# Convolution fed from the grams' transposed features, its loops written out, and the first lot's norm, router and splits set between its later tiles

### What is the reference?

```python
x = x + conv0(ln_c(x))            # ln_c: normalise over the 256 channels of each position
t = tokens(x)                     # 2048 tokens x 256 channels
t = t + moe0(ln_t(t))             # softmax router, 8 of 16 experts, silu(g) * u, width 192
x = image(t)
x = x + moe1(ln_c(x))             # 2 of 8 experts, gelu(x w1) * (x w3), width 256
t = tokens(x)
t = t + moe2(ln_t(t))             # 2 of 8 experts and a shared one, gelu, width 1024

def conv0(feature):               # feature: 8 images, 256 channels, 16 x 16
    norm = sqrt(sum(feature * feature, over channels))
    fn = feature / max(norm, 1e-12)
    fp = pad(fn, 2 on each side)
    sims = [sum(fp[:, :, r:16 + r, cc:16 + cc] * fn, over channels)
            for cc in range(5) for r in range(5)]
    x = concatenate([feature, stack(sims)])          # 256 + 25 rows
    return relu(einsum('bihw,oi->bohw', x, conv_w) + conv_b)
```

### What does the change do?

The gram stage keeps each transposed image in f32 (`fnT32`, one more ScalarE eviction for each image), and the convolution's own channels are multiplied from it, so that the second normalisation, transpose and copy of each tile are gone. Since these rows have unit length, ScalarE multiplies the product by the row's length (`length`) as it takes it out of PSUM, and the correlation part, now a product of its own beside it in the bank, is added on VectorE. Four PSUM banks and four buffers hold tiles in place of two. The correlation rows are taken out of PSUM in two halves, each as its products are done, and are no longer copied tile by tile. The register loops of these two stages are written out. Five of the eight weight looks stand ahead of the first residual, three between tiles 7 and 10; the norm of lot 0, its rows, logits, scales and softmax stand between the residuals of tiles 4 to 15, and the norm of the other 12 tiles behind the last residual. TensorE waits for all 16 residuals before its first gate and up product. The unused function `router` goes.

```diff
-        conv_w = spare[:, 0:KC * C].rearrange("p (k n) -> p k n", k=KC)
-        vol_w = spare[0:OFFSETS + 1, KC * C:(KC + 1) * C]
+        conv_weights = R[:, n_scratch + TOKENS // 8 * 9:n_scratch + TOKENS // 2 * 3]
+        conv_w = conv_weights[:, 0:KC * C].rearrange("p (k n) -> p k n", k=KC)
+        vol_w = conv_weights[0:OFFSETS + 1, KC * C:(KC + 1) * C]
...
-        volT = carve(o, TOKENS); o += TOKENS
+        volT = carve(n_scratch + TOKENS // 2 * 3, TOKENS); o += TOKENS
+        fnT32 = carve(n_scratch + TOKENS // 2 * 5, KC * TOKENS).rearrange("p (b k n) -> p b k n", b=IMAGES, k=KC)
         fn2 = carve(o, 4 * C).rearrange("p (b i c) -> p b i c", b=2, i=2); o += 4 * C
-        volcur = carve(o, 2 * P)[0:32].rearrange("p (b n) -> p b n", b=2)
+
+        conv_own = fn2.rearrange("p b i c -> p (b i) c")
...
+        length = var
...
-            link(pool.memset(volcur, 1.0))
+            link(pool.memset(volT[0:32], 1.0))
...
-            def image(b, p, first=False):
+            nc.scalar.activation(lt[1][:], lt[3][:], ACT.Sqrt, scale=float(C)).then_inc(std_ok, 1)
+
+            def image(b, p):
                 act.wait_ge(fnT_ok, b + 1)
-                if not first:
+                nc.scalar.activation(fnT32[:, b], ps[:, 4 + 2 * p, :].rearrange("p (k n) -> p k n", k=KC), ACT.Copy)
+                if b >= 2:
                     act.wait_ge(gram_ok, b - 1)
                 nc.scalar.activation(padT[:, p, 0, :, PAD * COLS:(PAD + ROWS) * COLS],
                                      ps[:, 4 + 2 * p, :].rearrange("p (k n) -> p k n", k=KC), ACT.Copy, scale=FEATURE_SCALE).then_inc(pad_high, 1)
 
-            for b in range(2):
-                image(b, b, True)
-            with act.Fori(1, IMAGES // 2) as m:
-                for p in range(2):
-                    image(m * 2 + p, p)
-            act.wait_ge(vol_ok, 1)
+            for b in range(IMAGES):
+                image(b, b % 2)
             for half in range(2):
+                act.wait_ge(vol_ok, half + 1)
                 n = QUERIES // 2
                 src = ps[0:OFFSETS, 2 * half:2 * half + 2, :].rearrange("k b (q g) -> k (b q) g", g=GROUPS)
                 nc.scalar.activation(volT[0:OFFSETS].rearrange("k (g q) -> k q g", q=QUERIES)[:, n * half:n * (half + 1), :], src,
                                      ACT.Copy, scale=1 / FEATURE_SCALE).then_inc(vol_out, 1)
-            act.wait_ge(vol_out, 2)
-
-            def feature_T(t, b, first=False):
-                if not first:
-                    act.wait_ge(conv_ok, t - 1)
-                nc.scalar.activation(volcur[0:OFFSETS, b], volT[0:OFFSETS, bass.ts(t, P)], ACT.Copy)
-                act.wait_ge(fT_ok, t + 1)
-                nc.scalar.activation(hT[:, b, 0:KC, :], ps[:, 4 + 2 * b, 0:KC * P].rearrange("p (k n) -> p k n", k=KC), ACT.Copy).then_inc(fT_out, 1)
-
-            for t in range(2):
-                feature_T(t, t, True)
-            with act.Fori(1, TILES // 2) as m:
-                for b in range(2):
-                    feature_T(m * 2 + b, b)
-
-
-            std()
+            def own_part(t):
+
+                act.wait_ge(conv_ok, t + 1)
+                if t >= 4:
+                    act.wait_ge(x1_ok, t - 3)
+                nc.scalar.activation(conv_own[:, t % 4], ps[:, t % 4, 0:C], ACT.Copy, scale=length[:, t:t + 1]).then_inc(own_ok, 1)
+
+            def root(i, lo, hi, turn):
+
+                nc.scalar.activation(lt[3][:, 0:1], scaled_eps[:, 0:1], ACT.Sqrt)
+                act.wait_ge(moments_ok, turn)
+                nc.scalar.activation(lt[0][:, lo:hi], moments[:, lo:hi, 1], ACT.Sqrt, scale=1 / TOKEN_SCALE ** 2, bias=scaled_eps[:, i:i + 1]).then_inc(root_ok, 1)
...
-            act.wait_ge(conv_ok, TILES)
+            for t in range(LOT + 1):
+                own_part(t)
+            root(1, 0, LOT, 1)
+            own_part(5)
             for t in range(2):
                 rows_hi(0, t)
+            own_part(6)
+            own_part(7)
             for t in range(LOT):
                 rows_home(0, t, xnT[:, 0, :, :, t * P:(t + 1) * P], (6, 4)[t % 2])
                 if t + 2 < LOT:
                     rows_hi(0, t + 2)
+                own_part(8 + t)
+            for t in range(12, TILES):
+                own_part(t)
             act.wait_ge(scales0_ok, 1)
             for j in range(SPLIT_AHEAD):
                 weights_hi(j)
             softmax0(0)
+            root(1, LOT, TILES, 2)
...
+            def look0(m):
+
+                dve.wait_ge(w0_in[m >= PAIRS - 3], 80 * (3 if m >= PAIRS - 3 else PAIRS - 3))
+                nc.vector.tensor_reduce(peaks0[:, m * 9:(m + 1) * 9], regQ[:, m * W0:(m + 1) * W0].rearrange("p (b n) -> p b n", n=C), AX.X, ALU.max,
+                                        apply_absolute_value=True).then_inc(dv, 1)
+                step[0] += 1
+
+            def peaks0_in():
+
+                dve.wait_ge(dv, step[0])
+                by_block = peaks0.rearrange("p (j b) -> p j b", b=9)
+                nc.vector.tensor_reduce(peak0[:, 0:1], by_block[:, :, 0:6], AX.XY, ALU.max)
+                nc.vector.tensor_reduce(peak0[:, 1:2], by_block[:, :, 6:9], AX.XY, ALU.max).then_inc(peak_ok, 1)
+
+            def residual(t):
+
+                both = conv_own[:, t % 4]
+                dve.wait_ge(own_ok, t + 1)
+                link(nc.vector.tensor_tensor(both, both, ps[:, t % 4, C:2 * C], ALU.add))
+                nc.vector.scalar_tensor_tensor(out=X[:, t, :], in0=both, scalar=0.0, in1=X[:, t, :], op0=ALU.max, op1=ALU.add).then_inc(x1_ok, 1)
+                dve.wait_ge(x1_ok, t + 1)
+                tile_stats(t).then_inc(stats, 1)
...
-            with dve.Fori(0, IMAGES // 2 - 1) as m:
-                for p in range(2):
-                    feature(m * 2 + (2 + p), p)
-                    image_lo(m * 2 + (1 + p), 1 - p)
-                    image_gram(m * 2 + p, p)
+            for b in range(IMAGES - 2):
+                feature(b + 2, b % 2)
+                image_lo(b + 1, 1 - b % 2)
+                image_gram(b, b % 2)
...
-            def tile_feature(t, b, first=False):
-                if not first:
-                    dve.wait_ge(fT_ok, t - 1)
-                x = X[:, t, :] if isinstance(t, int) else at(X, t)
-                nc.vector.tensor_scalar(xcur[:, b], x, mean[:, bass.ds(t, 1)], rstd[:, bass.ds(t, 1)], ALU.subtract, ALU.mult).then_inc(f_ok, 1)
-
-            def residual(t, b):
-                x = X[:, t, :] if isinstance(t, int) else at(X, t)
-                dve.wait_ge(conv_ok, t + 1)
-                nc.vector.scalar_tensor_tensor(out=x, in0=ps[:, b, 0:C], scalar=0.0, in1=x, op0=ALU.max, op1=ALU.add).then_inc(x1_ok, 1)
-                dve.wait_ge(x1_ok, t + 1)
-                nc.vector.bn_stats(st[:, t, :] if isinstance(t, int) else at(st, t), x).then_inc(stats, 1)
-
-            for t in range(2):
-                tile_feature(t, t, True)
-
-
             dve.wait_ge(small_in, 16 * 11)
             nc.vector.tensor_reduce(peak_b[:], bias_f[:, 0:FD], AX.X, ALU.max, apply_absolute_value=True).then_inc(bias_peak, 1)
-            dve.wait_ge(w0_in, 80 * PAIRS)
-
-            with dve.Fori(0, TILES // 2 - 1) as m:
-                for b in range(2):
-                    tile_feature(m * 2 + (2 + b), b)
-                    residual(m * 2 + b, b)
-
-                nc.vector.tensor_reduce(peaks0[:, bass.ds(m * 9, 9)],
-                                        regQ[:, bass.ds(m * W0, W0)].rearrange("p (b n) -> p b n", n=C), AX.X, ALU.max,
-                                        apply_absolute_value=True).then_inc(dv, 1)
-            step[0] += TILES // 2 - 1
-            for t in range(TILES - 2, TILES):
-                residual(t, t % 2)
-            nc.vector.tensor_reduce(peaks0[:, 9 * (PAIRS - 1):9 * PAIRS], regQ[:, n_0 - W0:n_0].rearrange("p (b n) -> p b n", n=C),
-                                    AX.X, ALU.max, apply_absolute_value=True).then_inc(dv, 1)
-            step[0] += 1
-            dve.wait_ge(dv, step[0])
-            by_block = peaks0.rearrange("p (j b) -> p j b", b=9)
-            nc.vector.tensor_reduce(peak0[:, 0:1], by_block[:, :, 0:6], AX.XY, ALU.max)
-            nc.vector.tensor_reduce(peak0[:, 1:2], by_block[:, :, 6:9], AX.XY, ALU.max).then_inc(peak_ok, 1)
+            for m in range(PAIRS - 3):
+                look0(m)
...
-            norm(1, LN_EPS)
-            link(nc.vector.tensor_scalar(rstd_s[:], rstd[:], TOKEN_SCALE, None, ALU.mult))
-            widen(1, 5, 2, peak0_T)
-            nc.vector.scalar_tensor_tensor(out=shift_s[:], in0=mean[:], scalar=-1.0, in1=rstd_s[:], op0=ALU.mult, op1=ALU.mult).then_inc(normed_ok[0], 1)
+            for t in range(LOT + 1):
+                residual(t)
+            norm_fast(1, 0, LOT, 1, normed_ok[0])
             for t in range(2):
                 rows_of(0, t)
+            residual(5)
             for t in range(2):
                 rows_lo(0, t)
```

(203 more changed lines are left out.)

5 lines of the change are left out of this document (1 added, 4 removed).

### What does the profiler show before the change?

How to read it: one execution, slowest core, us unless ns; L and a number is a source line. 1 busy time by engine, 2 the same in 40 slices (tenths; PEclk the granted TensorE clock), 3 DMA queues, 4 the chain that set the end, 5 groups by cost and what they waited for, 6 DMA issues and landing times.

```text
span 1116.6 us, 19980 instructions
## 1 busy us (share of the span) xinstructions
PE 955.3 (86%) x6861; PEld 617.1 (55%) x6861; DVE 646.5 (58%) x1335; ACT 461.9 (41%) x689; POOL 365.1 (33%) x335
## 2 busy tenths in 40 slices
PE   3696599899999999999278885599689999999995
PEld 2453255555665566565145553367356777777774
DVE  6666367559568766965757765487753333333332
ACT  1211565533464333333246774477433333333331
POOL 5700122223333333332047774100222333333322
PEclk9855699999999999999679997699989999999998
DMA  8500222156456776661226654932121222222221
GB/s 273 168 0 1 58 58 58 58 163 192 134 171 187 203 207 204 195 180 38 95 59 205 215 183 134 196 116 75 38 80 25 39 39 39 39 39 41 42 35 19
DMA packets 65628, 120.09 MB, mean 108 GB/s; under 512 B 10195, under 2 KB 35976, under 8 KB 65539
## 3 DMA queue, kind: packets, MB, share of 16 engines
q1 hardware_dynamic: 51139, 95.25, 28.4%
q0 software_dynamic: 14400, 23.60, 10.1%
HBM read 101.91 MB, written 16.91 MB: 106 GB/s over the span
## 4 chain that ended last, share of the span: by engine, by line
PE 39%; issue 28%; POOL 15%; DVE 10%; DMA 4%; ACT 3%; DVEq 0%; POOLq 0%; SPq 0%; ACTq 0%
POOL h L648 11%; PE ps L1695 9%; PE ps L1696 8%; PE ps L1697 8%; PE ps L1690 4%; POOL hT L655 2%; PE ps L2139 2%; PE ps L1758 2%; POOL answers_by_choice L669 1%; PE ps L1999 1%; DVE R L1473 1%; PE ps L1759 1%; PE ps L2092 1%; PE ps L2094 1%; PE ps L2093 1%
## 5 line engine op out<-in xcount | busy, mean ns | idle before, releaser
L648 POOL TENSOR_TENSOR h<-h,R 128x512 f32<-128x512 f32 x96 | 127.5, 1329 | 346.5 <-ACT h L797 273.2
L1695 PE MATMUL ps<-R 128*128 128x512 f16 (+1 forms) x448 | 154.5, 358 | 20.0 <-DVE R L1227 13.2
L1696 PE MATMUL ps<-R 128*128 128x512 f16 (+1 forms) x448 | 154.3, 357 | 0.0
L1697 PE MATMUL ps<-R 128*128 128x512 f16 (+1 forms) x448 | 154.1, 357 | 0.0
L1256 DVE TENSOR_TENSOR h<-ps,h 128x512 f32<-128x512 f32 x96 | 66.3, 690 | 120.7 <-POOL h L648 120.3
L803 ACT ACTIVATE hT<-h 128x512 f16<-128x512 f32 x96 | 60.5, 630 | 175.9 <-DVE h L1256 170.0
L983 ACT ACTIVATE h<-ps,unscale 128x1024 f32<-128x1024 f32 x39 | 43.5, 1116 | 181.4 <-PE ps L1697 181.4
L700 POOL DMA_INDIRECT out_tokens<-ybuf,token x39 | 61.8, 1585 | 165.0 <-DVE ybuf L1670 165.0
L1695 PE MATMUL ps<-R,hT 128*128 x390 | 106.6, 273 | 2.8 <-DVE h L1536 1.2
L1883 PE MATMUL ps<-R,hT 128*128 128x256 f16 x384 | 104.7, 273 | 2.5 <-DVE hT L1260 2.5
L1696 PE MATMUL ps<-R,hT 128*128 x390 | 106.6, 273 | 0.0
(11 more groups left out here) (334 smaller groups left out, 2018.2 us busy)
## 6 DMA issues: line engine op xcount, KB each, us to landing
R<-weights_by_expert SPq DMA_DIRECT2D x192, 128.0 KB, 3.7
R<-in_w SPq DMA_DIRECT2D x46, 512.0 KB, 4.0
spare<-in_w SPq DMA_DIRECT2D x42, 512.0 KB, 4.1
R<-in_wgu SPq DMA_DIRECT2D x32, 192.0 KB, 5.9
R<-in_wd SPq DMA_DIRECT2D x8, 384.0 KB, 6.1
X<-answers_by_choice POOLq DMA_DIRECT2D x6, 512.0 KB, 10.5
X<-in_x SPq DMA_DIRECT2D x4, 512.0 KB, 5.6
R<-in_w2c SPq DMA_DIRECT2D x4, 512.0 KB, 4.3
```

Of the source, the lines that this page charges most:

```text
L648: pool.tensor_tensor(s_gate[:, b], s_gate[:, b], combs[:, n % RING], ALU.mult).then_inc(m_comb, 1)
L1695: nc.tensor.matmul(out, a_hi, w_hi, start=start, stop=False)
L1696: nc.tensor.matmul(out, a_hi, w_lo, start=False, stop=False)
L1697: return nc.tensor.matmul(out, a_lo, w_hi, start=False, stop=stop)
```

### How fast was the old version?

| what | value |
|---|---|
| median of 3 runs | 1118.99 us (1118.79 to 1119.82) |
| the profiled execution's own time | 1118.32 us |
| span of the profiled execution | 1116.6 us |
| TensorE busy in the span | 955.3 us (86%) |
| VectorE, ScalarE, GpSimd busy | 646.5, 461.9, 365.1 us |
| TensorE granted clock, mean of the span | 0.925 |
| granted clock at 30 to 40, 40 to 50, 50 to 60 us | 1.00, 0.83, 0.57 |
| granted clock in each 10 us from 60 to 120 us | 0.50 |
| TensorE busy from 60 to 100 us, from 100 to 120 us | 37.31, 4.78 us |
| DMA share at 20 to 40, 40 to 50, 50 to 120 us | 1.08, 0.19, at most 0.01 |

### What was predicted before the run?

VectorE was taken as the limit, nearly tied with TensorE: looks to about 49 us, 40 us of work to 89, about 10 us more, so first gate and up product 19 to 20 us earlier; 1099.5 us, range 1092 to 1107.

### Did it help?

Change in run time: -1.1%.

The changed kernel takes 1106.85 us (median of 4 runs, 1105.93 to 1108.78) beside 1119.4 us for the kernel before on the same chip: a ratio of 0.9888, 95% interval 0.9869 to 0.9906, 12.5 us less. The profiled span is 1105.6 us, against 1116.6 us before.

A forecast was written before the change was run, and what follows sets the result against it.

The forecast's parts named there:

- Sixteen pairs of transposes take away 11 us: In the convolution on TensorE: removing 16 pairs of transposes, 0.69 us of transposes per tile, saves 11 us.
- A tile costs TensorE 2.87 us: In the convolution: 1.71 us for own channels and 1.16 us for the correlation part per tile, at clock 0.50.
- VectorE becomes the limit and TensorE stalls 3 us for the first looks: Convolution start: VectorE's five weight looks run to about 49 us; TensorE, only four tiles ahead, stalls some 3 us.
- 40 us of work for VectorE: Looks' end to first low split: 13 residuals, three looks, norm, rows, scales and softmax, about 40 us, to 89 us.
- The halved eviction gives 1.5 us: Around the shift products, before the convolution: halving the eviction of the correlation rows saves about 1.5 us.
- the rival that written-out code costs time here: Unrolled code fetched while weights fill the DMA engines, plus mutual engine waits: if 25 us, 1124 us; slower given 0.04.
- The extra eviction per image costs 0 to 2 us: Gram stage: one added eviction of 0.6 us per image, where ScalarE has idle time, costs 0 to 2 us.
- About 10 us at the end: Before the first gate and up product: low splits, softmax with table load, residuals 13 to 15; product at 99 to 101 us.
- The rest carries through: After the first gate and up product: everything as before, so the 19 to 20 us gained should reach the end.

### Why was the prediction right in direction and range, and which steps of it missed?

The forecast was 1099.5 us in a range of 1092 to 1107 us; the kernel takes 1106.85 us. It is faster, as forecast, by 12.5 us where 19 to 20 us were summed. That it lies inside the range is in part luck: it is 0.15 us below the upper end, two of the four runs are above it, and the steps that missed below made the kernel slower than summed, one of them excepted, the work of VectorE.

**The main cause.** The stretch from the first convolution instruction to the first gate and up product fell from 78.19 us to 64.53 us. Taking the change apart in this stretch gives three parts.

| step, from one kernel to the next | stretch, us | difference |
|---|---|---|
| kernel before | 78.19 | |
| new convolution; eighth look and lot 0's work behind the last residual | 70.60 | -7.59 |
| eighth look set between tiles 9 and 10 | 68.03 | -2.57 |
| lot 0's work set among tiles 5 to 15: the changed kernel | 64.53 | -3.50 |

The sum is 13.66 us, and the later start of the convolution takes 1.66 us of it: 12.0 us, as the first gate and up product shows (119.48 to 107.48 us). The largest part is thus the convolution without the second norm and transpose of every tile and without the register loops. With two transposes per tile put back in a kernel that had nothing between its tiles, the stretch grew by 5.11 us, so they are worth two thirds of the 7.59 us.

The rest is for the most part that TensorE no longer waits for VectorE. Before the change it waited seven times ahead of a tile's transposes, 5.0 us in all, six of these times behind a weight look; two of the waits:

```profile
51.56 0.69 PE L1690 MATMUL ps<-ident,xcur 128*128 128x128 f32 x2 [1.92 <-DVE xcur L1093]
...
59.08 0.69 PE L1690 MATMUL ps<-ident,xcur 128*128 128x128 f32 x2 [0.50 <-DVE xcur L1093]
```

None is left in the new convolution, but 6.8 us at full clock are lost. With TensorE's gram loop written out in the kernel before, its clock was 0.50 throughout, as in the new convolution; there the stretch was 79.71 us, 9.11 us above the 70.60. The transposes are 5.11 us of that and six waits of 0.49 us are 2.9 us. About 1 us is not assigned, and neither the waits nor the register loops of the convolution were taken out by themselves.

**Sixteen pairs of transposes take away 11 us: missed.** The sum used the 0.69 us of their row. Instructions of TensorE overlap in the trace: the next product starts 0.48 us into the pair and then takes 1.84 us for 2.00 to the one behind it. A pair costs 0.32 us, 5.1 us in all.

**A tile costs TensorE 2.87 us: missed by 0.28 us.** It is the same error, seen from the other side. The 1.71 us for the own channels were read in the chain of waits where transposes stood ahead of that product. Without them it takes 2.01 us, and a tile 3.15 us, 4.5 us more over 16 tiles.

**VectorE becomes the limit and TensorE stalls 3 us for the first looks: missed.** The looks end at 47.23 us, when TensorE is in its second tile, and four banks bridge that: it does not stall at all. The forecast had them end at 49 us, but even so four tiles of its own 2.87 us, begun near 39.8 us, last until 51.3 us, so that its own numbers leave no stall. After that the step summed 40 us of work for VectorE up to 89 us. VectorE was busy for 32.4 us from 47.23 to 93.69 us and waited for the other 14 us, most of it for ScalarE and through it for TensorE; the first norm, put at 3.5 us, took 1.0. That the two engines are nearly tied was right from 73.5 us on, where VectorE was busy 18.99 of 20.18 us, but TensorE lost only 1.00 us to it. On the whole TensorE sets the pace.

**Where the time went.** The sum had TensorE's end near 88.4 us (49, and 39.4 for twelve tiles and the router); it came at 98.1 us, 9.7 us later. The convolution's later start is 3.2 us of it (42.95 us for some 39.8, an estimate: the old start at 41.29 us less the forecast 1.5 us). Another 2.3 us is that the sum had four tiles done by 49 us, where its own numbers give 51.3. The tile's price is 4.5 us, and the router among the tiles gives back 0.3 us, being 4.7 us for the 5 that were summed.

**The halved eviction gives 1.5 us: right, at 1.7 us, but a gap that the sum did not have takes more.** From the last shift product to the convolution TensorE now waits 1.98 us where it waited 3.70 us. The convolution begins 1.66 us later even so: ahead of the last 8 of 128 shift products TensorE stands 3.41 us with nothing to wait for that the trace shows, while the DMA share is 1.08. With only TensorE's gram loop a register loop again the gap was gone, the convolution began at 40.12 us, and the kernel took 1103.52 us, 3.3 us less, its runs all below those of the changed kernel. So the rival that written-out code costs time here had a part in it, 3 us of the 25 it was given. The Trainium skill, page Runtime: NRT & Kernel Launch, section Instruction fetch mechanics, says that code streams in by itself in blocks and that crossing a block's border is mostly hidden. If this gap is such a border, the 3.41 us speak against "mostly" at a DMA share of 1.08, but the trace does not name what TensorE waited for. The kernel before with the same loop written out had no gap, so the length of the code alone does not decide it, and what makes the gap stays open.

**The extra eviction per image costs 0 to 2 us: right, at 0.** The first shift product starts at 34.03 us, 34.23 us before the change.

**About 10 us at the end, low splits, softmax and three residuals ahead of the first gate and up product: right as a number, by another path.** The forecast counted them from VectorE's first low split, and from there it is 8.0 us (99.47 to 107.48 us). What it did not have stands ahead of that: ScalarE takes its four high splits of the weights, 3.3 us, only after its eviction of the last tile, so they start at 98.62 us although the scales were ready at 92.43 us, and VectorE waits 5.79 us for them. From TensorE's last product it is 9.4 us (98.11 to 107.48 us): that eviction, the splits, 1.28 us of table load, then the softmax, the last of three low splits and the residuals of tiles 14 and 15. Whether high splits set between the last evictions would shorten this was not run. The placement's net worth is 3.5 us, not the 8.1 us by which this tail is shorter, since the router's products and its waits lengthen the TensorE stage by 4.6 us (55.16 us for 50.53).

**The rest carries through: right.** From the first product with the up part to the end it is 984.9 us before and 986.1 us after.

### What carries over to other kernels?

The price of a TensorE instruction in a row of others is the distance from start to start with its real neighbours, and it changes when a neighbour goes: a pair of transposes of 0.69 us was worth 0.32 us. Work set between the tiles of a stage is free only on an engine that idles there; here the tail lost 8.1 us and the stage gained 4.6 us, while one look moved to where VectorE idled cost nothing there and gave its full 2.57 us. Look also at the order of work on each engine: a split that was ready to start 6 us earlier stood behind the last tile's eviction. Read a written-out stretch for a gap that nothing explains, as here at a DMA share of 1.08: one register loop kept was worth 3.3 us.

### What did the runs show of the hardware that was not expected?

The clock did not come back with a busy TensorE. In the changed kernel it is 0.50 through the f32 convolution, with TensorE busy 10.00 us in each 10 us from 50 to 80 us, and it was 0.50 too in the kernel whose gap was gone. In the same stage the kernel before had 1.00 from 44.5 to 51.3 us, with TensorE busy 4.58 of 6.8 us, and with two transposes of the identity per tile the clock was 0.84 between 76 and 86 us, with TensorE busy 6.68 of 10 us, after it had been busy 32.00 of 32 us at 0.50 (42 to 74 us). What decides it there stays open. The Trainium skill, page TensorE: Matmul & The Clock Gate, section What's actually happening, says that the throttled state is the default and that activity releases it; in this f32 stage 30 us of a TensorE shown as fully busy did not release it, and the measured 0.50 decides here.

The f32 products of this stage show a price for the change from one to the next: a tile's own product behind a correlation part takes 2.01 us in the chain of waits, behind two transposes 1.71 us, both at a clock of 0.50; from its start to the start of the correlation part it is 2.00 and 1.84 us.
